# TensorE transposes in the first four row blocks of a graph layer, and column blocks held for three rows

**Trace summary.** The page is one execution under the profiler, slowest core; times in us unless marked ns, Lnnn a source line. Parts: engine busy times, 40 slices in busy tenths (PEclk is TensorE's granted clock), DMA queues, the critical chain, the costliest instruction groups (busy, mean ns, idle before and its releaser), DMA issues.

```text
span 1653.0 us, 13935 instructions
## 1 busy us (share of the span) xinstructions
PE 1219.0 (74%) x3170; PEld 589.4 (36%) x3170; DVE 1189.4 (72%) x1702; ACT 679.2 (41%) x2897; POOL 946.2 (57%) x1266
## 2 busy tenths in 40 slices
PE   1005243477587598598899789898898989896698
PEld 1002021233233243343344344444444444442454
DVE  4566575766867888798699579786868768675644
ACT  2444444544544555455555013433333333335111
POOL 1022312434536465577487558999999899875001
PEclk9998667778799699799899899999999999998589
DMA  8999999999999999999799768887888788794455
GB/s 281 410 313 327 328 316 317 312 300 339 316 293 321 304 294 312 293 290 292 211 292 292 220 196 240 245 248 238 267 251 247 231 250 251 224 265 118 91 134 146
DMA packets 240435, 438.68 MB, mean 265 GB/s; under 512 B 88264, under 2 KB 138568, under 8 KB 240352
## 3 DMA queue, kind: packets, MB, share of 16 engines
q0 software_dynamic: 153472, 288.45, 59.5%
q1 hardware_dynamic: 86880, 149.35, 27.5%
HBM read 415.69 MB, written 20.97 MB: 264 GB/s over the span
## 4 chain that ended last, share of the span: by engine, by line
PE 38%; DVE 22%; DMA 22%; POOL 10%; issue 5%; ACT 2%; SPq 1%; DVEq 0%; ACTq 0%; POOLq 0%
PE acc L608 25%; DMA raw<-in_adj 22%; DVE turned L953 9%; POOL raw L1383 8%; PE acc L808 4%; DVE part_c L973 3%; PE bank_ab L695 3%; DVE part_n L959 2%; DVE raw L969 1%; DVE store L992 1%; ACT bank_ab L831 1%; PE bank_c L688 1%; PE bank_c L690 1%; PE bank_c L689 1%; DVE turned L1157 1%
## 5 line engine op out<-in xcount | busy, mean ns | idle before, releaser
L1383 POOL DMA_DIRECT2D raw<-in_adj x1024 | 726.4, 716 | 506.9 <-DVE part_n L959 232.3
L608 PE MATMUL acc<-turned,store 128*128 128x512 f32 x2048 | 942.4, 618 | 91.0 <-DVE turned L953 79.8
L953 DVE STREAM_TRANSPOSE turned<-raw 128x2048 f32<-128x2048 f32 x256 | 583.9, 2297 | 135.4 <-PE acc L608 128.9
L608 PEld LDWEIGHTS acc<-turned,store 128*128 128x128 f32 x2048 | 405.6, 200 | 605.7 <-issue 522.8
L831 ACT ACTIVATE bank_ab<-raw 128x256 f32<-128x256 f32 x576 | 213.9, 371 | 266.6 <-DMA raw<-in_adj 183.2
L885 ACT ACTIVATE turned<-turned,neg_mx 128x64 f32<-128x64 f32 x512 | 170.6, 336 | 190.0 <-POOL turned L1429 189.6
L973 DVE TENSOR_REDUCE part_c<-raw 128x3 f32<-128x768 f32 x144 | 135.6, 942 | 92.4 <-DMA raw<-in_adj 91.3
L959 DVE TENSOR_REDUCE part_n<-raw 128x1 f32<-128x1024 f32 x112 | 132.2, 1208 | 76.5 <-DMA raw<-in_adj 76.5
L825 ACT ACTIVATE bank_ab<-raw 128x1024 f32<-128x1024 f32 x112 | 114.8, 1025 | 93.0 <-DMA raw<-in_adj 88.5
L638 PE MATMUL bank_d<-mid,row_st 128*128 128x4 f32 x32 | 8.1, 359 | 178.7 <-DVE nat L1023 178.7
L831 ACT ACTIVATION_READ_ACCUMULATOR bank_ab<-raw 128x1 f32 x576 | 107.5, 187 | 0.0
(11 more groups left out here) (220 smaller groups left out, 926.3 us busy)
## 6 DMA issues: line engine op xcount, KB each, us to landing
raw<-in_adj POOLq DMA_DIRECT2D x1024, 256.0 KB, 6.3
raw<-in_adj SPq DMA_DIRECT2D x112, 1024.0 KB, 9.6
raw<-sw_dram SPq DMA_DIRECT2D x64, 256.0 KB, 6.9
sw_dram<-turned POOLq DMA_DIRECT2D x56, 256.0 KB, 4.6
store<-in_x SPq DMA_DIRECT2D x32, 128.0 KB, 5.8
x_in<-in_x SPq DMA_DIRECT2D x16, 256.0 KB, 4.3
out_x<-turned POOLq DMA_DIRECT2D x16, 256.0 KB, 4.4
x_in<-in_L_ffn_hy_in_w SPq DMA_DIRECT2D x9, 256.0 KB, 4.8
```

Of the source, the lines that this page charges most:

```text
L608: ins = pe.matmul(acc[b][:, :], sup[:, u.J * NW + w, :], columns(u)[:, w, :], start=(u.first and w == 0), stop=(u.last and w == NW - 1), s ...
L953: dve.transpose(columns(u)[:, :, p.r * PR:(p.r + 1) * PR].rearrange("p w (u q) -> p u w q", q=Q), raw[:, p.slot, :].rearrange("p (u w q) - ...
L1383: pool.dma_start(raw[Q * a:Q * (a + 1), p.slot, :], src).then_inc(g_in[p.slot], 16)
```

**Timings so far.**

| | before |
|---|---|
| median of 3 runs | 1657.53 us (1654.31 to 1662.07) |
| the profiled execution's own time | 1655.15 us |
| its span | 1653.0 us |
| TensorE busy | 1219.0 us (74%) |
| VectorE busy | 1189.4 us (72%) |
| ScalarE busy | 679.2 us (41%) |
| GpSimd busy | 946.2 us (57%) |
| read from and written to HBM | 415.69 MB, 20.97 MB |
| chain that ended last | PE 38%, DVE 22%, DMA 22%, POOL 10% |

**Task.**

```python
A_hat = adj + eye(8192)
d_inv_sqrt = sum(A_hat, axis=1) ** (-0.5)
support = layernorm(x) @ W.T
x = x + relu((d_inv_sqrt[:, None] * A_hat * d_inv_sqrt[None, :]) @ support)
# then, on layernorm(x):
sw = softmax((xm @ W_slice.T + b_slice) / temp)   # 8 heads x 64 slices for each of 8192 rows
st = einsum('bhnc,bhng->bhgc', fx, sw)            # gather into 64 slices
# ... a small scan and mixing over the 64 slices gives ot ...
out = einsum('bhgc,bhng->bhnc', ot, sw)           # scatter back to the rows, with sw once more
x = x + out @ out_w.T + out_b
```

**Change tried.** With FLIPPED = 4, the units of row blocks 0 to 3 are fetched like the summed pieces (4 KB rows, SyncE's queue). TensorE transposes them in 128 x 128 squares into three PSUM banks, and ScalarE and VectorE copy alternate groups into the place that VectorE's transpose filled; TensorE's matmuls of an earlier unit are put between the groups. A piece's columns on the partitions stand in another order than before, so the weighted x of row blocks 0 to 3 is held in one order ("P"), written to DRAM and read back in the other ("C") for row blocks 4 to 7. With HELD = (0, 1, 2), the units of blocks (0,1), (1,2) and (2,3), one above the diagonal, are kept in SBUF until the weights of the next row block are known, contracted in the first pass, and not read again: the second pass has 50 units. The second buffer for this shares its place with the weights of the later layers, which are turned from row block 5 on and no longer from 2. ScalarE's unused row-sum outputs go to SBUF and no longer to PSUM. In the second pass ScalarE, no longer VectorE, writes the normalised rows, and SyncE, no longer GpSimd, issues the stores of the softmax weights.

```diff
-HELD = ()
+FLIPPED = 4
+HELD = (0, 1, 2)
+LEAD = 6
+LAG = 1
...
+    def flip(self, u):
+
+        u.flip0 = self.flips
+        self.flips += GROUPS
+        now = self.waiting.pop(0) if self.waiting else None
+        w = 0
+        for i in range(GROUPS):
+            self.items.append(("flip", u, i))
+            if now is not None and i >= 1:
+                self.matmul(now, w)
+                w += 1
+        if now is not None:
+            self.matmul(now, w)
...
-        for item in sums[:2] + spread(below + keep, sums[2:]) + [("C", h, K) for h in range(2)]:
+        row, diagonal, held = [], [], []
+        for item in sums[:LEAD] + spread(keep + below, sums[LEAD:]) + [("C", h, K) for h in range(2)]:
...
+            u = Unit(K, h, J, J == 0, J == last, (2 * K + h) % 4, "P" if K < FLIPPED else "C")
             row.append(ring.unit(u))
             if kind == "H":
...
+            order.free(u.buf_before)
+            if u.kind == "P":
+                order.flip(u)
+            if J < K:
+                order.waiting.append(u)
+                order.waiting += carried
+                carried = []
+            elif J == K:
+                diagonal.append(u)
+            if u.kind == "C":
+                while len(order.waiting) > 1:
+                    order.contract()
...
+        late = sb("late", [P, 2 * NW * HB])
+        kept = [ap.rearrange("p (h w n) -> p h w n", h=2, w=NW)
+                for ap in (store[:, 6 * NW * D:6 * NW * D + 2 * NW * HB], late[:, :])]
...
+            def store_sup(J):
+                wait_deg(sp, "scaled", J)
+                sp.dma_start(sup_dram[J].rearrange("(p w) d -> p w d", w=NW), support(J, "P")).then_inc(sup_out[J], 16)
+
+            def load_sup(J):
+                sp.wait_ge(sup_out[J], 16)
+                for a in (0, 2, 1, 3):
+                    src = sup_dram[J, a * WC:(a + 1) * WC, :].rearrange("(w q) d -> q w d", q=Q)
+                    sp.dma_start(support(J, "C")[Q * a:Q * (a + 1)], src).then_inc(sup_in[J], 16)
...
+                        store_sup(K - 1)
+                    if reached(10) and K == FLIPPED - 1:
+                        load_sup(0)
+                        load_sup(1)
+                    if reached(10) and K == FLIPPED:
+
+                        sp.wait_ge(mm_done, held_end)
+                        load_sup(2)
+                        load_sup(3)
+
+                        sp.wait_ge(mm_done, flipped_end)
+                        for J in range(FLIPPED):
+                            sp.wait_ge(sup_out[J], 16)
...
+            work = [(last_unit[f - 2] + 3, 0, f) for f in range(2, FB)]
+            work += [(i + 5, 1, k) for i in range(U2) for k in tile_steps[i]]
+            for _, kind, k in sorted(work):
+                if kind == 0:
+                    load_x(k)
+                elif k < LATE:
+                    store_sw(k)
...
+            def flip(u, i):
+                g = u.flip0 + i
+                p = u.pieces[i // (GROUPS // 2)]
+                if i % (GROUPS // 2) == 0:
+                    pe.wait_ge(a_in[p.slot], p.landed)
+                    if p.J == p.K:
+                        pe.wait_ge(diag_done, 4 * p.K + 2 * p.h + p.r + 1)
+                if g >= 3:
+
+                    pe.wait_ge((copied_a, copied_v)[(g - 3) % 2], (g - 3) // 2 + 1)
+                elif g == 2:
+                    pe.wait_ge(c_copied, 1)
+                w0 = 2 * (i % (GROUPS // 2))
+                for w in range(2):
+                    for t in range(2):
+                        src = raw[:, p.slot, t * BK:(t + 1) * BK].rearrange("p (c w) -> p w c", w=NW)[:, w0 + w, :]
+                        at = (2 * w + t) * P
+                        ins = pe.transpose(flip_bank(g)[:, at:at + P], src, ident[:, :])
+                ins.then_inc(flipped, 1)
...
+            def junk_of(p, u):
+
+                place = (x_in[:, :, :, :].rearrange("p a t d -> p (a t d)") if p.K < W_ROW
+                         else rows[:, 0:2, :].rearrange("p b n -> p (b n)"))
+                if u is None:
+                    return place[:, 0:BK]
+                return place[:, u * WC:(u + 1) * WC] if u < ACT_U - 1 else junk[:, :]
...
+                to, bank = flip_copy(u, i)
+                act.activation(to, bank, ACT.Copy).then_inc(copied_a, 1)
...
+            def normalised(q):
+                if q < TILES:
+                    act.wait_ge(shift_done, q // T4 + 1)
+                    if q >= XN:
+                        act.wait_ge(tt_done, q - XN + 1)
+                    act.activation(xn[:, q % XN, :], x1[:, q, :], ACT.Identity, scale=rstd[:, q:q + 1],
+                                   bias=shift[:, q:q + 1]).then_inc(xa_done, 1)
...
+                dve.tensor_copy(to, bank).then_inc(copied_v, 1)
...
+            def finish_shift(f):
+                own = slice(f * T4, (f + 1) * T4)
+                dve.wait_ge(rstd_done, f + 1)
+                dve.scalar_tensor_tensor(shift[:, own], mvx[:, own, 0], -1.0, rstd[:, own], ALU.mult, ALU.mult)\
+                    .then_inc(shift_done, 1)
...
-                    if q < LATE:
-                        pool.dma_start(sw_dram[q * P:(q + 1) * P, :], sw[:, q % 2, :]).then_inc(sw_out[q % 2], 16)
```

More of the change, by code:

```diff
@@ L91, in unit, with __init__, matmul, contract @@
     def unit(self, u):
-        pieces = [self.piece("C", u.K, u.h, r, u.J, u) for r in range(2)]
-        u.ready = pieces[-1].n + 1
-        return u, pieces
+        u.pieces = [self.piece(u.kind, u.K, u.h, r, u.J, u) for r in range(2)]
+        u.ready = u.pieces[-1].n + 1
+        return u, u.pieces
+class TensorOrder:
+    def __init__(self):
+        self.items, self.waiting, self.m, self.flips = [], [], 0, 0
+    def matmul(self, u, w):
+        self.items.append(("matmul", u, w))
+        if w == NW - 1:
+            u.m, u.end = self.m, len(self.items)
+            self.m += 1
+    def contract(self):
+        u = self.waiting.pop(0)
+        for w in range(NW):
+            self.matmul(u, w)
+    def free(self, u):
+        while u is not None and u.m is None:
+            self.contract()
+    def flip(self, u):
[10 more added lines that the diff above has]
+            self.matmul(now, w)
+    def degrees(self, K):
+        self.items.append(("degrees", K, len(self.items)))
 def plan_readings(blocks, ring):
-    first, second, order = [], [], []
+    first, second, order = [], [], TensorOrder()
     buf_user, seq = {}, 0
-    held = {}
+    carried = []
+    held_before = []
+    def take(u, buf):
+        u.buf = buf
+        u.buf_before = buf_user.get(buf)
+        buf_user[buf] = u
     for K in range(blocks):
-        skip = K + 1 if K in HELD else K
         last = K + 1 if K in HELD else K
-        sums = [("N", h, r, J) for J in range(skip + 1, blocks) for h in range(2) for r in range(2)]
+        sums = [("N", h, r, J) for J in range(last + 1, blocks) for h in range(2) for r in range(2)]
         below = [("C", h, J) for J in range(K) for h in range(2)]
         keep = [("H", h, K + 1) for h in range(2)] if K in HELD else []
-        row, diagonal = [], []
-        for item in sums[:2] + spread(below + keep, sums[2:]) + [("C", h, K) for h in range(2)]:
+        row, diagonal, held = [], [], []
+        for item in sums[:LEAD] + spread(keep + below, sums[LEAD:]) + [("C", h, K) for h in range(2)]:
             if item[0] == "N":
@@ L116, in plan_readings @@
             kind, h, J = item
[L117 removed]
+            u = Unit(K, h, J, J == 0, J == last, (2 * K + h) % 4, "P" if K < FLIPPED else "C")
             row.append(ring.unit(u))
             if kind == "H":
[L120 to L121 removed]
+                take(u, ("held", K % 2, h))
+                held.append(u)
             else:
[L123 removed]
+                take(u, ("turned", seq % TURNED))
                 seq += 1
[L125 to L130, removed]
[L131 to L142 removed]
+            order.free(u.buf_before)
[4 more added lines that the diff above has]
+                order.waiting += carried
+                carried = []
+            elif J == K:
[3 more added lines that the diff above has]
+                    order.contract()
+        first.append(row)
+        order.degrees(K)
+        if K < blocks - 2:
+            order.waiting += held_before + diagonal
+        else:
+            carried = held_before + diagonal
+        held_before = held
     third = {b for b in range(TURNED)} - {u.buf[1] for u in diagonal}
@@ L147, in plan_readings @@
         for J in range(start, blocks):
-            u = Unit(I, h, J, J == start, J == blocks - 1, (f + 2) % 4)
+            u = Unit(I, h, J, J == start, J == blocks - 1, (f + 2) % 4, "C")
+            i = len(second)
             second.append((f, *ring.unit(u)))
[L150 to L153, removed]
+            take(u, ("turned", min(third) if i == 0 else (i + seq) % 2))
             if i == 1:
[L155 to L162, removed]
+                order.waiting += carried
+            order.waiting.append(u)
```

(103 more changed lines are left out.)

335 lines of the change are left out of this document (193 added, 142 removed).

**Forecast.** The first pass was taken as bound by transfers, the second mostly by TensorE. 1657 us, less 45 (row blocks 0 to 3), plus 5 (row blocks 4 to 7), less 40 (second pass), gave about 1577 us, range 1520 to 1645.

**Effect.** New time over old: 1.0253, so slower.

The changed kernel takes 1698.99 us (1695.66 to 1701.94, 4 runs) where the kernel before, timed beside it, takes 1655.92 us: a ratio of 1.0253, interval 1.0217 to 1.0289. It is slower by 43 us; 1577 us had been forecast.

The account below looks back on a forecast made before the run.

Parts of the forecast that it names:

- The first four row blocks: Row blocks 0 to 3 of the first pass: about 45 us less, with all transfers in 4 KB rows by the hardware queue.
- bound by transfers: First pass, row blocks 0 to 3: 134 MB at an estimated 360 GB/s take 373 us in place of 425.
- window of 425 us: First pass up to 425 us, taken as the present time of row blocks 0 to 3, with DMA share 0.95.
- fits on the whole, tightly in row block 3: Row blocks 0 to 3: TensorE's transposes and matmuls need some 270 of 375 us, with little room in row block 3.
- 208 matmuls at 0.46 (942.4 us for 2048), 96 us: Row blocks 0 to 3: TensorE's matmul work there, put at 96 us beside the transposes.
- 170 us: Row blocks 0 to 3: TensorE's 832 added transposes, four together costing near 0.2 us each.
- Row blocks 4 to 7: Rest of the first pass: perhaps 5 us more, for the reload of the weighted x and SyncE's waits.
- Stay as they are: Row blocks 4 to 7: unchanged and bound by transfers, apart from the perhaps 5 us more.
- The second pass: Six of 56 units fewer, and part of 53 us of TensorE's waits for normalised rows gone: 40 us less.
- the 22 forecast: Second pass: six units fewer, counted as 48 matmuls, spare TensorE 22 us.
- The way to slower: Row blocks 0 to 3: waits on three PSUM banks and copies cost 100 us, ending near 1720 us; slower given 0.10.

**Why the prediction was wrong.**

It forecast 80 us less and 43 us more was measured. A unit is half a block of adj, contracted in eight matmuls; a tile is 128 finished rows on their way to the softmax. The largest single cause of the slower time is the holding of the six units above the diagonal: without it the changed kernel took 1666.7 us, 31 us less. Beside it stand the unit left behind the degree sums (20 us) and the weights turned late (13 us alone on the kernel before). These three come to some 64 us, if they add, which was not run; what is left of the change would then win about 20. Row blocks 0 and 1 took 26 us less.

**The first four row blocks, forecast 45 us shorter, measured 5.** That they would be bound by transfers once their rows were 4 KB long held for row blocks 0 and 1 (26 us won, at 349 and 378 GB/s where 360 had been assumed). The forecast's window of 425 us was not the right start: row block 3 ended at 447.4 us. The step that failed is that TensorE's work "fits on the whole, tightly in row block 3": the tightness was given no price, and there it is what cost the time. The sum before it came out by two errors that cancel. "208 matmuls at 0.46 (942.4 us for 2048), 96 us" takes records for matmuls: the profile counts two records for one float32 matmul of this kernel, and a unit has eight matmuls in the code and 16 records in the timeline, 6.87 us. The 2048 records are 128 units and not 256, so 208 matmuls are 26 units times 6.87, 179 us. The transposes were sized too high (170 us; four follow each other in 0.44 us at the full clock, 92 us for 832), so the sum, 271 us, is as forecast, by luck. But the work is not spread evenly. Row block 3 has ten units to contract, 69 us, and eight to transpose, 28 us: 97 us of TensorE at its best, nearly all of it behind the first pieces of the row block, in whose 21 us it is busy 8. It took 133 us with TensorE busy 107, and SyncE's loads waited 100 us for slots that TensorE had still to transpose. When the matmuls there were cut to half their columns, row block 3 fell to 115 us; when no units were held, to 114 us, and the four row blocks were then 30 us shorter than before.

**Row blocks 4 to 7, forecast 5 us longer, measured 38.** "Stay as they are" failed twice. The buffer for the held units takes the place of the later layers' weights, so these are turned in row blocks 5 and 6, where SyncE's loads of adj stand behind its waits for TensorE. Moving only that in the kernel before made these two row blocks 21 us longer, as in the changed kernel (24 us); how much of it is SyncE's waiting and how much TensorE's added work is open. And the plan keeps one unit waiting where nothing is interleaved with it. With that unit contracted before the degree sums again, row block 7 took 12.4 us less and the second pass 13.6 us less, the kernel 20 us less. Neither is in the rows of before; both could be read in the diff.

**The second pass, forecast 40 us shorter, measured 8 longer.** That TensorE does six units less is right, and by the same miscount it is 41 us and not the 22 forecast. The failed step is that the pass would become shorter by them. The 60 tiles of the row work stay, and with 47 in place of 53 units to go with, 13 units carry two tiles and not 7. The second tile cannot hide behind a unit: 9.15 us pass between two units where 1.66 do with one tile. Spreading the tiles over 47 units in the kernel before, which also starts them six units later, made its second pass 49 us longer, which is more than the 41 us that six units are worth. With no units held the second pass was 577 us, within 3 us of the changed kernel's. The rest of the 8 us is the late unit at the start of the pass (13.6 us) less what the moved duties win in it (7.8 us). ScalarE's writing of the normalised rows did shorten the wait it was meant for (79.0 us when VectorE wrote them, 54.6 us when ScalarE did), but the last tiles then lost 7.5 us, which is most of the 8 us that they took more than before, and in all the kernel moved by 5 us at most.

**The way to slower** was named as a chain through three PSUM banks that costs 100 us. That chain exists (14 us of waits for ScalarE's copies in row block 3), and pieces did stay in their slots there, but behind TensorE's own work; the kernel became slower by what was left out.

**What to carry to other kernels.**

Count an engine's work by the time from one unit to the next in the timeline, and by stage: a count of records need not be the count of instructions in the code, and a budget that fits four stages together can still fail in the last of them. Work taken out of a loop that carries other work on its back is worth only what remains when the other work is spread over fewer rounds; ask what the most crowded round looks like afterwards. When a schedule is made for one stage (a unit kept waiting to be interleaved), see what it does in the stages that have nothing to interleave.

**What the runs showed of the hardware.**

One float32 matmul over 512 columns is two records that start 0.43 us apart at the full clock (16 records of a unit in 6.87 us). One float32 transpose of 128 x 128 is one record, and four transposes follow each other in 0.44 us with the granted clock at 1.00 (from 359.4 to 371 us of the changed kernel, between matmuls). In its row block 0, where TensorE had only transposes, four took some 0.86 us from 101 to 110 us, with TensorE busy 7.2 of these 9 us and the granted clock at 0.51.

The first pass at 4 KB rows reached 406 and 412 GB/s in the first pieces of row blocks 1 and 2 of the changed kernel; at 1 KB rows by the software queue, row block 7 of the kernel before runs at 291 to 293 GB/s from 820 us on, with the DMA share at 1.04 to 1.05.
